# A four-layer graph network on one core: the ten lists that order its engines' work are laid out anew

## The chip, the cores and the metric

The kernel runs on one core of one Trainium2 chip. The metric is the device time of one execution in microseconds (us). The core's engines are TensorE (PE in the profile; its weight loads are PEld), ScalarE (ACT), VectorE (DVE), GpSimd (POOL) and SyncE (SP), which only issues transfers here.

## The reference

The input `x` holds 128 graphs of 64 nodes with 512 features, `adj` one 64 by 64 matrix for each graph. Four layers follow each other; each starts with a layer norm and a relu and adds its result to `x`.

```python
h = jnp.maximum(_layernorm(x, axis=-1), 0.0)
x = x + _L0_gnn_ref(h, adj, W1, b1, gamma, beta, W2, b2)   # hypergraph: H=(adj!=0); 512 -> 1024, layer norm, 1024 -> 512
h = jnp.maximum(_layernorm(x, axis=-1), 0.0)
x = x + _L1_gnn_ref(h, adj, W1, b1, W2, b2, W3, b3)        # three times adj @ (x @ W) + b
h = jnp.maximum(_layernorm(x, axis=-1), 0.0)
x = x + _L2_gnn_ref(h, adj, Wv, bv, aw, ab, Wk, bk)        # attention weights, then sum over k<3 of T^k x @ Wk[k]
h = jnp.maximum(_layernorm(x, axis=-1), 0.0)
x = x + _L3_gnn_ref(h, adj, W)                             # relu([x, adj @ x / deg] @ W^T)
```

All of it is float32.

## The kernel before

**Tiles.** The 8192 rows of `x` are 64 tiles of 128 rows (two graphs each). Four tiles, called slots 0 to 3, make a group; a layer walks through 16 groups, numbered 0 to 15. Layer 0 has its groups 0, 1 and 2 written out, 3 to 14 in a hardware loop and 15 written out; layers 1 to 3 have 0 and 1 written out, 2 to 14 in the loop, and 15 written out.

**Products.** A product of a tile with a 512 by 512 weight is done in halves of float32: `w_hi`, `w_lo` and `col_hi`, `col_lo` (or `row_...`) are a value's rounded part and its rest, and `product` issues three matmuls for each pair of operands (lines L704, L705, L706: hi by hi, lo by hi, hi by lo). ACT makes the hi part with a copy (`copy`, L1006), DVE or POOL the lo part with a subtraction (`lo_of`, L1338 on DVE, L1738 on POOL). Some products of a pair of tiles are done as seven products of quarters in place of eight; their steps are called `p1`, `p2`, `p6`, `p5`, `p7`, `p3`, `p4`, with `c11`, `c12`, `c21`, `c22` putting the result together and `sums`, `sumsplit`, `q1`, `s5` making operands.

**Steps and lists.** The work of a group is cut into steps such as `("tra", 1)`: the name of the step and its slot (or pair). Each of the four computing engines walks through one and the same list of steps and issues, for each, the instructions that are its own share of it; a step that an engine has no share in costs it nothing. Semaphores tie the engines to each other, so that an engine waits within a step until what it reads has been made. So the list sets, on each engine, what stands in front of what; where a step stands too early on an engine it blocks all that is behind it. A step with `_n` belongs to the next group (or the first group of the next layer). The ten lists are `order_hyper`, `order_turn` and `order_seven` (layer 0: groups 0, 1, and 2 to 14), `order_gcn`, `order_diffuse`, `order_mean` (layers 1 to 3) and `last_hyper`, `last_gcn`, `last_diffuse`, `last_mean` (group 15 of each layer, which also begins the next layer). SP has an order of its own, which no list touches.

**Staged weights.** The weights of later layers are loaded and split between the steps. The table `STAGING` says, for a layer and group (-1 is the last), behind which entry of its list which piece comes: `"load6"` is a batch of loads that ACT issues (`load_weights`, L1033, two to four transfers of 256 KB), a number is one piece that is split, ACT making `w_hi<-raw` and POOL `w_lo<-raw`. A load waits until the pieces of the batch before it have left the buffer `raw`, the splits wait until the load has landed.

**Steps that are spoken of below.** `stats` and `norm`: layer norm and relu of a coming tile (on ACT `x_in<-x_in,shift,rstd` or `normed<-...`, L1060). `relu0` (ACT, L1003), `mid` (DVE statistics of 1024 values, L1464) and `midnorm` (ACT, L1139): the inner layer norm of layer 0. `seedb` and `seed`: ACT writes a bias into PSUM before a product adds to it (`ps<-beta_bc`, `ps<-bk_bc`). `tra`, `tr`: PE transposes (L746), ACT and DVE copy them out. `lina`, `linb`, `lin0`: products. `adj0`, `adj1`: products with the adjacency. `hprep`: DVE reads the adjacency (L1369). `sums0`: four additions on DVE (L1416 to L1421). `resid`: POOL adds to the residual (L1831, L1833). In layer 0 the `scaled` copy of a product is L1359 on DVE.

Of the kernel before, what the change touches and what calls it, by code (L numbers as in the profile page):

```python
# [39 lines left out]
def order_hyper():  # L40
    return [
        ("lin1", 0), ("mid", 0), ("adj0", 3), ("lin1", 1), ("mid", 1), ("adj0hi", 3), ("midnorm", 0),
        ("midnorm", 1), ("resid", 0), ("lin1", 2), ("resid", 1), ("tra", 0), ("seedb", 0), ("lin1", 3), ("mid", 2),
        ("tra", 1), ("mid", 3), ("resid", 2), ("seedb", 1), ("midnorm", 2), ("trb", 0), ("lina", 0),
        ("hprep_n", 0), ("lina", 1), ("stats_n", 0), ("hprep_n", 1), ("midnorm", 3), ("tra", 2), ("hprep_n", 2),
        ("trb", 1), ("tra", 3), ("seedb", 2), ("hprep_n", 3), ("resid", 3), ("seedb", 3), ("linb", 0),
        ("binc_n", 0), ("binc_n", 1), ("trb", 2), ("binc_n", 2), ("lina", 2), ("stats_n", 1), ("stats_n", 2),
        ("linb", 1), ("lina", 3), ("stats_n", 3), ("adjb", 0), ("trb", 3), ("norm_n", 0), ("norm_n", 1),
        ("hyp_n", 0), ("binc_n", 3), ("norm_n", 2), ("linb", 2), ("split_n", 0), ("adjb", 1), ("hyp_n", 1),
        ("split_n", 1), ("linb", 3), ("split_n", 2), ("adjb", 2), ("hyp_n", 2), ("adj0_n", 0), ("adj0hi_n", 0),  # L50
        ("adjb", 3), ("hyp_n", 3), ("adj0hi_n", 1), ("deg_n", 0), ("adj0_n", 1), ("adj0_n", 2), ("adj0hi_n", 2),
        ("norm_n", 3), ("deg_n", 1), ("split_n", 3),
    ]

def order_turn():
    return [
        ("resid", 0), ("lin1", 0), ("stats_n", 0), ("adj0", 3), ("mid", 0), ("adj0hi", 3), ("hprep_n", 0),
        ("midnorm", 0), ("lin1", 1), ("mid", 1), ("seedb", 0), ("seedb", 1), ("lin1", 2), ("midnorm", 1),
        ("hprep_n", 1), ("mid", 2), ("tra", 0), ("midnorm", 2), ("lin1", 3), ("tra", 1), ("lina", 0), ("resid", 1),  # L60
        ("mid", 3), ("tra", 2), ("resid", 2), ("trb", 0), ("norm_n", 0), ("stats_n", 1), ("hprep_n", 2),
        ("trb", 1), ("resid", 3), ("hprep_n", 3), ("seedb", 2), ("midnorm", 3), ("binc_n", 0), ("lina", 1),
        ("norm_n", 1), ("binc_n", 1), ("stats_n", 2), ("linb", 0), ("tra", 3), ("lina", 2), ("binc_n", 2),
        ("trb", 2), ("linb", 1), ("seedb", 3), ("norm_n", 2), ("adjb", 0), ("hyp_n", 0), ("stats_n", 3),
        ("binc_n", 3), ("split_n", 0), ("linb", 2), ("norm_n", 3), ("lina", 3), ("trb", 3), ("split_n", 1),
        ("hyp_n", 1), ("adjb", 1), ("adj0hi_n", 0), ("split_n", 2), ("adj0_n", 0), ("adjb", 2), ("linb", 3),
# [1944 lines left out]
```

How the kernel before makes its waits and increments, by code:

```python
        def wait_pair(eng, done, step, layer, g, u, before=0):  # L458
            steps = IN_PAIR[done]
            count = (nq if done in ("products", "copied", "sums") else np_)(layer, g, u)
            eng.wait_ge((s2 if done == "seeded" else sp2)[done],
                        (count - before) * len(steps) + (steps.index(step) + 1 - len(steps) + (done == "products") * 2 * SLOTS))
# [3 lines left out]
        def wait_pair0(eng, done, step, g, u, before=0):  # L467
            steps = {**IN_PAIR, **IN_PAIR0}[done]
            base = 2 * SLOTS if done in ("products", "corners") else 0
            eng.wait_ge((s0 if done in IN_PAIR0 else sp2)[done],
                        (np0(g, u) - before) * len(steps) + (base - len(steps) + steps.index(step) + 1))
# [22 lines left out]
        def wait_split(eng, blocks):  # L495
            by_vector = min(blocks, block_end[0]) // 2
            eng.wait_ge(s["raw_lo"], blocks - by_vector)
            if by_vector:
                eng.wait_ge(s["raw_lo_v"], by_vector)
# [12 lines left out]
        def load_seven(eng, j):  # L513
            if j:
                eng.wait_ge(sw["lo"], 4)
            else:
                wait_split(eng, block_end[0])
                eng.wait_ge(s["column_sums"], 2 * KB)
            for op in ("B11", "B12", "B21", "B22"):
                rows, cols = (op[1] == "2") * 2 * P + j * P, (op[2] == "2") * F
                eng.dma_start(seven_raw(op), w0a[rows:rows + P, cols:cols + F]).then_inc(raw_loaded[SEVEN_RAW[op]], 16)
```

## Time and profile before

| | |
|---|---|
| median of 3 runs | 2593.72 us |
| the three runs | 2591.68, 2593.72, 2595.63 us |
| span of the profiled execution | 2591.5 us |
| PE busy, weight loads (PEld) | 2554.0 us (99%), 2138.6 us (83%) |
| DVE, ACT, POOL busy | 1796.6 us (69%), 1494.4 us (58%), 1637.7 us (63%) |
| mean rate of the transfers | 76 GB/s |
| matmuls | 12770 |

The span runs from the first to the last instruction of one execution; of what lies around it the profile gives no number of its own, and the three timed runs lie 0.2 to 4.1 us above the span. An engine is busy while it executes; the rest is time in which it waited for another engine, for a transfer, or for the issue of an instruction.

### The profile page before, as it was taken

What the parts mean: (1) busy time and instruction counts of PE and PEld (TensorE: products, weight loads), DVE (VectorE), ACT (ScalarE), POOL (GpSimd) and SP (SyncE); (2) the same over time, 40 slices, a digit from 0 to 9 for tenths busy, and PEclk for the clock granted to TensorE, in tenths of its full rate; (3) what the DMA queues carried; (4) which work ended last, traced back from release to release, by engine and by line L of the source; (5) the groups of instructions that cost most, each with busy time, mean ns of one, the idle gap of its engine ahead of it and who ended that gap; (6) DMA issues with size and microseconds to landing.
All of it is one profiled execution on the core that took longest, in us unless ns stands there. A gap on an engine that the chain in (4) does not pass through costs nothing.

```text
span 2591.5 us, 45988 instructions
## 1 busy us (share of the span) xinstructions
PE 2554.0 (99%) x12770; PEld 2138.6 (83%) x12770; DVE 1796.6 (69%) x4137; ACT 1494.4 (58%) x2775; POOL 1637.7 (63%) x2532
## 2 busy tenths in 40 slices
...
GB/s 135 55 60 46 42 38 42 45 39 43 42 43 48 112 68 53 51 53 51 49 51 53 47 80 77 76 87 91 78 98 77 90 86 108 139 137 146 158 136 119
DMA packets 146546, 197.41 MB, mean 76 GB/s; under 512 B 55603, under 2 KB 55603, under 8 KB 146486
## 3 DMA queue, kind: packets, MB, share of 16 engines
...
## 4 chain that ended last, share of the span: by engine, by line
PE 87%; DVE 5%; issue 3%; POOL 2%; DMA 2%; ACT 1%; SPq 1%; DVEq 0%; ACTq 0%; POOLq 0%
PE ps L704 25%; PE ps L706 24%; PE ps L705 24%; PE ps L721 6%; PE ps L746 4%; PE ps L724 2%; DVE stats L1464 1%; DMA adj_in<-adj_t 1%; DVE wide L1359 1%; POOL w_lo L1738 1%; DVE wide L1416 0%; SPq L645 0%; DMA x_res<-out 0%; POOL x_res L1881 0%; POOL row_lo L1738 0%
## 5 line engine op out<-in xcount | busy, mean ns | idle before, releaser
L704 PE MATMUL ps<-w_hi,col_hi 128*128 128x512 f32 x2152 | 858.1, 399 | 4.0 <-DVE w_lo L1338 1.5
L706 PE MATMUL ps<-w_hi,col_lo 128*128 128x512 f32 x2152 | 842.2, 391 | 0.0
L705 PE MATMUL ps<-w_lo,col_hi 128*128 128x512 f32 x2152 | 840.4, 391 | 0.0
L706 PEld LDWEIGHTS ps<-w_hi,col_lo 128*128 128x128 f32 x2152 | 404.8, 188 | 87.9
L704 PEld LDWEIGHTS ps<-w_hi,col_hi 128*128 128x128 f32 x2152 | 405.2, 188 | 82.5 <-issue 3.8
L705 PEld LDWEIGHTS ps<-w_lo,col_hi 128*128 128x128 f32 x2152 | 405.9, 189 | 77.4
L1006 ACT ACTIVATE col_hi<-ps 128x512 fp32r<-128x512 f32 x456 | 258.9, 577 | 177.3 <-PE ps L724 89.8
L1767 POOL TENSOR_TENSOR var_eps<-moments,eps_ln 128x1 f32<-128x1 f32 x256 | 52.6, 205 | 422.1 <-DVE moments L1355 422.0
L704 PE MATMUL ps<-w_hi 128*128 128x512 f32 x736 | 300.5, 408 | 12.3 <-DVE wide L1359 5.5
L706 PE MATMUL ps<-w_hi,w_lo 128*128 128x512 f32 x736 | 288.7, 392 | 0.0
L705 PE MATMUL ps<-w_lo,w_hi 128*128 128x512 f32 x736 | 287.7, 391 | 0.0
L1738 POOL TENSOR_TENSOR row_lo<-normed,row_hi 128x512 fp32r<-128x512 f32 x160 | 207.5, 1297 | 95.5 <-ACT row_hi L1006 94.7
L721 PE MATMUL ps<-adj_both,row_hi 128*128 128x256 f32 x1024 | 247.4, 329 | 0.9 <-DVE deg L1399 0.8
L724 PE MATMUL ps<-adj_both,row_lo 128*128 128x128 f32 x1024 | 228.4, 223 | 0.0
L1338 DVE TENSOR_TENSOR col_lo<-ps,col_hi 128x512 fp32r<-128x512 f32 (+1 forms) x256 | 163.4, 648 | 68.3 <-ACT col_hi L1006 68.2
L721 PEld LDWEIGHTS ps<-adj_both,row_hi 128*128 128x128 f32 x1024 | 193.9, 189 | 10.0 <-issue 3.2
L724 PEld LDWEIGHTS ps<-adj_both,row_lo 128*128 128x128 f32 x1024 | 196.8, 192 | 5.6
L1006 ACT ACTIVATE wide<-ps 128x512 f32<-128x512 f32 (+1 forms) x248 | 133.5, 539 | 109.6 <-PE ps L706 50.8
L1003 ACT ACTIVATE row_hi<-ps 128x512 fp32r<-128x512 f32 x128 | 76.5, 597 | 204.6 <-PE ps L706 204.5
L1342 DVE TENSOR_TENSOR wide<-ps,col_hi 128x512 f32<-128x512 f32 x200 | 137.1, 686 | 76.4 <-ACT col_hi L1006 75.1
L1352 DVE BATCH_NORM_STATS2 stats<-x_in 128x6 f32<-128x512 f32 x256 | 174.9, 683 | 21.6 <-DMA x_in<-out 19.7
L704 PEld LDWEIGHTS ps<-w_hi 128*128 128x128 f32 x736 | 138.7, 188 | 49.7 <-DVE wide L1359 11.1
...
## 6 DMA issues: line engine op xcount, KB each, us to landing
out<-x_res SPq DMA_DIRECT2D x256, 256.0 KB, 2.0
...
x_res<-out SPq DMA_DIRECT2D x128, 256.0 KB, 3.2
...
```

Of the source, the lines that this page charges most:

```text
L704: nc.tensor.matmul(out_ap, lhs_hi, rhs_hi, start=start, stop=False, **checks)
L705: nc.tensor.matmul(out_ap, lhs_hi, rhs_lo, start=False, stop=False, **checks)
L706: return nc.tensor.matmul(out_ap, lhs_lo, rhs_hi, start=False, stop=stop, **checks)
L721: nc.tensor.matmul(at, row_hi[:, t, k * P:(k + 1) * P], adj_both[:, t, :, :].rearrange("p h n -> p (h n)"), start=k % 2 == 0, stop=False, ...
L724: last = nc.tensor.matmul(at[:, 0:P], row_lo[:, t, k * P:(k + 1) * P], adj_hi[:, t, :], start=False, stop=True, skip_group_check=True)
L746: last = nc.tensor.transpose(ps[:, t, 0, k * P:(k + 1) * P], rows[:, k * P:(k + 1) * P], ident[:])
L1003: return nc.scalar.activation(out_ap, in_ap, ACT.Relu)
L1006: return nc.scalar.activation(out_ap, in_ap, ACT.Copy)
L1338: return V.tensor_tensor(out_ap, full, f32(hi), ALU.subtract)
L1342: V.tensor_tensor(blocks(left), halves(t)[0], blocks(f32(col_hi[:, t, :])), ALU.subtract).then_inc(left_done, 1)
L1352: V.bn_stats(stats[:, t, 0:6], x_in[:, t, :]).then_inc(s["stats"], 1)
L1738: return Q.tensor_tensor(out_ap, full, f32(hi), ALU.subtract)
```

## The change

All ten lists hold the same steps as before, in another sequence. The places in `STAGING` are changed as well, since they count entries of the lists. No step has another body, no semaphore or buffer is another, and no instruction comes or goes. Of the diff, a few lines of one list and of the table stand here; the other nine lists are changed in the same manner.

```diff
 def last_diffuse():
     return [
-        ("c11", 1), ("seed", 1), ("p1", 1), ("sj", 1), ("stats_n", 0), ("p2", 1), ("p6", 1), ("s5", 1), ("c11h", 1),
-        ("alpha", 1), ("seed", 0), ("adj1", 0), ("norm_n", 0), ("stats_n", 1), ("p5", 1), ("p7", 1), ("lin0", 1),
-        ("c22", 1), ("stats_n", 2), ("tt", 1), ("seed", 3), ("adj1", 1), ("norm_n", 1), ("p3", 1), ("lin0", 0),
-        ("p4", 1), ("c21", 1), ("seed", 2), ("adj1", 2), ("tr_n", 0), ("adj0", 0), ("adj1", 3), ("lin0", 3),
-        ("stats_n", 3), ("tr_n", 1), ("adj0", 1), ("sums_n", 0), ("lin0", 2), ("adj0", 2), ("norm_n", 2),
-        ("sumsplit_n", 0), ("norm_n", 3), ("adj0", 3), ("tr_n", 2), ("p1_n", 0), ("p2_n", 0),
+        ("seed", 1), ("adj1", 0), ("p1", 1), ("c11", 1), ("sj", 1), ("seed", 0), ("p2", 1), ("seed", 3),
+        ("alpha", 1), ("c11h", 1), ("p6", 1), ("stats_n", 0), ("s5", 1), ("norm_n", 0), ("p5", 1), ("adj1", 1),
+        ("lin0", 0), ("stats_n", 1), ("c22", 1), ("tt", 1), ("p7", 1), ("p3", 1), ("tr_n", 0), ("c21", 1), ("p4", 1),
+        ("adj0", 0), ("norm_n", 1), ("stats_n", 2), ("lin0", 1), ("adj1", 2), ("adj1", 3), ("adj0", 1), ("lin0", 3),
+        ("seed", 2), ("norm_n", 2), ("stats_n", 3), ("tr_n", 1), ("lin0", 2), ("sums_n", 0), ("sumsplit_n", 0),
+        ("tr_n", 2), ("adj0", 2), ("adj0", 3), ("norm_n", 3), ("p1_n", 0), ("p2_n", 0),
     return [
...
-    (1, -1): {9: "load2", 24: 12, 26: 13, 32: 14, 36: 15, 63: "load3", 66: 16, 68: 17},
-    (2, -1): {1: "load5", 5: 20, 8: 21, 12: 22, 14: 23, 19: 24, 22: 25, 31: "load6", 34: 26, 36: 27, 40: 28, 42: 29,
+    (1, -1): {2: "load2", 25: 12, 26: 13, 32: 14, 35: 15, 62: "load3", 64: 16, 65: 17},
+    (2, -1): {0: "load5", 6: 20, 9: 21, 13: 22, 14: 23, 19: 24, 26: 25, 30: "load6", 36: 26, 38: 27, 39: 28, 42: 29,
...
```

Since one line above the lists has gone too, a line of the kernel after is numbered one lower than the same line before (L1033 becomes L1032). What moves on the engines is seen best in three places.

The first is on ACT near the end of layer 2, in `last_diffuse`. The rows here are: the copy of a transpose (`row_hi<-ps` or `col_hi<-ps`), relu of a finished tile (`wide<-ps`, waits `l2_adj0`), the batch of loads `load6` (`DMA raw<-w_t`), the copies of transpose `tr_n` 1 (`wide<-ps 128x256`, `col_hi<-ps 128x256`), the first staged piece behind that load (`w_hi<-raw`, waits `raw_loaded2`), and `norm_n` (`x_in<-x_in,shift,rstd`). Before:

```order
L1006 ACTIVATE row_hi<-normed 128x512 [waits l2_row1]
L1033 DMA raw<-w_t 128x512 [waits w_lo]
L1033 DMA raw<-w_t 128x512 x3
L1006 ACTIVATE wide<-ps 128x256 [waits pair_sums,pair_tr]
L1006 ACTIVATE col_hi<-ps 128x256
L1006 ACTIVATE w_hi<-raw 128x512 [waits raw_loaded2,pair_products]
L1003 ACTIVATE wide<-ps 128x512 [waits l2_adj0]
L1006 ACTIVATE w_hi<-normed 128x512 [waits w_made,pair_products]
L1003 ACTIVATE wide<-ps 128x512 [waits l2_adj0]
L1060 ACTIVATE x_in<-x_in,shift,rstd 128x512 [waits deviation]
```

And now, where `ps<-bk_bc` is `seed` of slot 2 and the first `x_in<-` row behind the loads is `norm_n` of slot 2:

```order
L1005 ACTIVATE row_hi<-normed 128x512 [waits l2_row1]
L1032 DMA raw<-w_t 128x512 [waits w_lo]
L1032 DMA raw<-w_t 128x512 x3
L1002 ACTIVATE wide<-ps 128x512 [waits l2_adj0]
L1005 ACTIVATE ps<-bk_bc 128x512 [waits pair_rowb_lo]
L1059 ACTIVATE x_in<-x_in,shift,rstd 128x512 [waits deviation]
L1005 ACTIVATE wide<-ps 128x256 [waits pair_sums,pair_tr]
L1005 ACTIVATE col_hi<-ps 128x256
L1005 ACTIVATE w_hi<-raw 128x512 [waits raw_loaded2,pair_products]
L1005 ACTIVATE w_hi<-normed 128x512 [waits w_made,pair_products]
L1005 ACTIVATE w_hi<-vecs 128x512 [waits pair_products,pair_sums]
```

`seed` of slot 2, which before stood far ahead of the loads, and `norm_n` of slot 2, which before stood behind the first `w_hi<-raw`, a second `w_hi` copy and two relus, now stand between the loads and the first `w_hi<-raw`.

The second is on ACT in `last_hyper`, the last group of layer 0: `midnorm` 1 is `wide<-wide,shift,rstd`, `relu0` 2 and 3 are `wide<-wide` rows, `norm_n` 0 is `normed<-x_in,shift,rstd`, `seedb` 2 is `ps<-beta_bc`, and the copies of `tra` 1 and `trb` 0 are `col_hi<-ps`. Before:

```order
L1139 ACTIVATE wide<-wide,shift,rstd 128x1024 [waits l0_deviation2]
L1003 ACTIVATE wide<-wide 128x1024 [waits l0_corners]
L1060 ACTIVATE normed<-x_in,shift,rstd 128x512 [waits resid,deviation]
L1006 ACTIVATE ps<-beta_bc 128x512 [waits l0_corners]
L1003 ACTIVATE wide<-wide 128x1024 [waits l0_corners]
L1283 DMA vecs<-b_0 128x512
L1283 DMA vecs<-b_1 128x512
L1006 ACTIVATE col_hi<-ps 128x512 [waits l0_tra]
```

And now:

```order
L1138 ACTIVATE wide<-wide,shift,rstd 128x1024 [waits l0_deviation2]
L1002 ACTIVATE wide<-wide 128x1024 [waits l0_corners]
L547 DMA raw<-w_0 128x512
L1005 ACTIVATE w_hi<-raw 128x512 [waits raw_loaded0]
L1002 ACTIVATE wide<-wide 128x1024 [waits l0_corners]
L1282 DMA vecs<-b_0 128x512
L1282 DMA vecs<-b_1 128x512
L1005 ACTIVATE ps<-beta_bc 128x512 [waits l0_corners]
L1005 ACTIVATE col_hi<-ps 128x512 [waits l0_tra]
L1005 ACTIVATE col_hi<-ps 128x512 [waits l0_lina,l0_trb]
```

`norm_n` 0 has left this piece (it comes after `midnorm` 3 now), and the second `relu0` stands right behind the staged piece.

The third is on DVE at the head of the loop of layer 0 (`order_seven`). The rows are the copy `scaled` of a product (L1359), `adj0hi` (L1403), `c22` of pair 0 (L1441), `hprep_n` 0 (L1369) and the first of the additions of `sums0` (L1416). Before:

```order
L1369 TENSOR_SCALAR inc_t,size<-adj_in 128x128
L471 REGISTER_ALU
L1432 REGISTER_ALU
L1359 SCALAR_TENSOR_TENSOR wide<-ps,deg,vecs 128x512
L1402 ISA
L1403 TENSOR_TENSOR wide<-ps,wide 128x512
L471 REGISTER_ALU
L1441 SCALAR_TENSOR_TENSOR wide<-ps,deg,wide 128x512
L1413 REGISTER_ALU
L1416 TENSOR_TENSOR wide<-wide 128x256
L1417 TENSOR_TENSOR wide<-wide 128x256
```

And now:

```order
L1358 SCALAR_TENSOR_TENSOR wide<-ps,deg,vecs 128x512
L1401 ISA
L1402 TENSOR_TENSOR wide<-ps,wide 128x512
L470 REGISTER_ALU
L1440 SCALAR_TENSOR_TENSOR wide<-ps,deg,wide 128x512
L1365 ISA
L1367 ISA
L1368 TENSOR_SCALAR inc_t,size<-adj_in 128x128
L1412 REGISTER_ALU
L1415 TENSOR_TENSOR wide<-wide 128x256
L1416 TENSOR_TENSOR wide<-wide 128x256
```

`hprep_n` 0 has moved from ahead of the `scaled` copy to right ahead of the additions. Behind the additions the DVE still has `c12`, `c21`, the copy of `q1`, the statistics `mid` 0 and `mid` 1 and then the `scaled` copy of `p6`, as before, with one `hprep_n` among them.

## Rows read from the trace of the kernel before

**Rows 1.** The page: span, and busy time of each engine.

```profile
span 2591.5 us, 45988 instructions
...
PE 2554.0 (99%) x12770; PEld 2138.6 (83%) x12770; DVE 1796.6 (69%) x4137; ACT 1494.4 (58%) x2775; POOL 1637.7 (63%) x2532
```

**Rows 2.** The waits of PE, whole span: us in total, times, longest.

```profile
PE ps L971 <- DVE aw_sum L1705: 7.0, 1, 7.0
PE ps L704 <- DVE wide L1359: 5.5, 13, 0.5
PE ps L704 <- POOL w_lo L1738: 5.0, 5, 2.6
...
PE ps L704 <- ACT wide L1006: 1.1, 1, 1.1
```

**Rows 3.** Stretches: length, busy PE, PEld, DVE, ACT, POOL, then PE's granted clock.

```profile
0.00:50.00 50.00, 35.93 (x155) 29.59 (x156) 39.76 (x90) 28.27 (x46) 39.63 (x66) 1.00 0.44 143
900.00:950.00 50.00, 50.00 (x270) 42.68 (x268) 34.85 (x62) 28.28 (x53) 27.70 (x37) 1.00 0.29 93
2200.00:2250.00 50.00, 46.21 (x204) 37.86 (x205) 32.30 (x74) 32.78 (x65) 41.57 (x60) 0.93 0.42 137
```

**Rows 4.** The timeline of PE, layer 2 to 3: start, us, instruction, idle before.

```profile
2187.24 0.39 PE L704 MATMUL ps<-row_hi,adj_both 128*128 128x512 f32 x1
...
2197.74 0.39 PE L705 MATMUL ps<-row_lo,adj_both 128*128 128x512 f32 x1
2197.97 0.39 PE L706 MATMUL ps<-row_hi,adj_both 128*128 128x512 f32 x1
2201.22 0.66 PE L746 MATMUL ps<-ident,x_in 128*128 128x128 f32 x4 [2.86 <-ACT x_in L1060]
...
2202.37 0.63 PE L706 MATMUL ps<-w_hi,col_lo 128*128 128x512 f32 x1
...
2205.36 0.40 PE L704 MATMUL ps<-w_hi,col_hi 128*128 128x512 f32 x1
...
2209.22 0.76 PE L704 MATMUL ps<-w_hi 128*128 128x512 f32 x1 [2.57 <-POOL w_lo L1738]
```

**Rows 5.** The timeline of ACT, same place; ACTq issues a transfer.

```profile
2189.31 0.60 ACT L1006 ACTIVATE ps<-bk_bc 128x512 f32<-128x512 f32 x1 [0.76 <-DVE row_lo L1338]
...
2192.39 1.79 ACTq L1033 DMA_DIRECT2D raw<-w_t  x4
...
2198.34 0.63 ACT L1006 ACTIVATE w_hi<-raw 128x512 fp32r<-128x512 f32 x1 [3.41 <-DMA raw<-w_t]
...
2200.35 0.81 ACT L1060 ACTIVATE x_in<-x_in,shift,rstd 128x512 f32<-128x512 f32 x1
```

**Rows 6.** The timeline of POOL, same place.

```profile
2189.61 1.30 POOL L1738 TENSOR_TENSOR w_lo<-raw,w_hi 128x512 fp32r<-128x512 f32 x1
...
2204.89 2.96 POOL L1738 TENSOR_TENSOR w_lo<-vecs,w_hi 128x512 fp32r<-128x512 f32 x2
```

**Rows 7.** The timeline of all engines, one pass of layer 0's loop.

```profile
254.73 1.30 POOL L1833 TENSOR_TENSOR x_res<-x_res,vecs 128x512 f32<-128x512 f32 x1
...
255.25 1.06 DVE L1416 TENSOR_TENSOR wide<-wide 128x256 f32<-128x256 f32 x1
...
256.23 0.41 DVE L1417 TENSOR_TENSOR wide<-wide 128x256 f32<-128x256 f32 x1
...
257.36 0.28 DVE L1369 TENSOR_SCALAR_CACHE_REDUCE inc_t<-adj_in 128x128 fp32r<-128x128 f32 x1
...
262.41 0.73 DVE L1359 SCALAR_TENSOR_TENSOR wide<-ps,deg,vecs 128x512 f32<-128x512 f32 x1
```

**Rows 8.** The timeline of all engines, last group of layer 0.

```profile
848.85 0.82 ACT L1060 ACTIVATE normed<-x_in,shift,rstd 128x512 f32<-128x512 f32 x1 [0.43 <-POOL shift L1773]
...
850.09 1.04 ACT L1003 ACTIVATE wide<-wide 128x1024 f32<-128x1024 f32 x1
...
853.31 0.50 PE L704 MATMUL ps<-w_hi,col_hi 128*128 128x512 f32 x1 [1.21 <-DVE col_lo L1338]
```

104 lines of the change are left out of this document (57 added, 47 removed), and 93 rows, old and new, of tables (LEAK, STAGING).

## The prediction

> **What bounds the kernel now.** I read the page first: PE is busy for 2554.0 of 2591.5 us [rows 1], and the change takes no matmul away. So at most 37.5 us, PE's idle time, can be won, and a little more where PE ran at its lower clock. Every other engine has a third of the span to spare. The question at each moved step is therefore only whether PE waits longer or shorter. The waits of PE say where: 7.0 us for the first operand of the attention vectors, at the start of the kernel, which no list moves; 13 waits of about 0.4 us, one in nearly every pass of layer 0's loop; five for a `w_lo` of POOL, 5.0 us together [rows 2]; and one of 2.9 us for `x_in` [rows 4]. The stretches put them in place: 14 us of the idle time lie in the first 50 us, 3.8 us and the only lowered clock (0.93 in the mean) in 2200 to 2250, where layer 2 turns into layer 3, and in layer 1's loop PE is busy for 50.00 of 50 us [rows 3]. The timeline shows what the turn from layer 2 to 3 costs: PE starts a matmul at 2197.97 and the next, a transpose of `x_in`, at 2201.22; from 2202.37 to 2205.36 seven matmuls start 0.427 us apart, where at full pace it is 0.23 (2197.74 to 2197.97); and at 2209.22 it has waited 2.57 us for POOL's `w_lo` [rows 4].
>
> The transfers explain it. ACT issues `load6` at 2192.39, which takes it 1.79 us, then stands 3.41 us at a `w_hi<-raw` until the load has landed, at 2198.34, and only after that copy, two relus and another copy comes `norm_n` 2, at 2200.35, on whose output the transpose waits [rows 5].
>
> **The change part by part.** All sums are made against the profiled span of 2591.5 us; the median lies 2.2 us above it, and I carry the difference over to it at the end.
>
> *Turn from layer 2 to 3* (`last_diffuse`, `STAGING`). Starts of PE beyond its even pace give, for the before: a wait for ACT's `wide` at 2176 (1.1 [rows 2], 1.3 with the pace lost around it), small ones of 0.7 together, 3.0 at the transpose (3.25 from start to start less 0.23), 2.7 at 2209.22: 7.7 us. The two spells of low clock, 2201.9 to 2205.3 and 2208.7 to 2212.2, cost 1.7 and 1.2 by the same count: 2.9 us. Now the after. PE does `p7`, `p3`, `p4` of the last pair earlier, so that `p4` ends near 2183.8 instead of 2187.2 [rows 4], and from there has `adj0` 0, `lin0` 1, `adj1` 2 and 3, `adj0` 1, `lin0` 3, `tr_n` 1: 5 pieces of up to 0.9 us and two of 2.7, so it comes to `lin0` 2 near 2192.6. `load6` is bound by POOL's `w_lo` of the piece before, done at 2190.9 [rows 6], so it is issued at 2190.9 instead of 2192.39. The first rival for PE is `seed` 2, which stands behind it on ACT: 2190.9 + 1.8 (issue) + 0.6 (relu) + 0.6 (the bias, as in [rows 5]) = 2193.8, so PE waits **1.2 us** there. `norm_n` 2 comes next, at 2193.8 to 2194.6, and is there long before its transpose: the wait of 3.0 us is gone. The load lands 5.95 us after its issue as before (2192.39 to 2198.34), so at 2196.85, 1.5 us earlier; `norm_n` 3 stands behind the `w_hi` made from it and behind relus, and I put the wait of its transpose at **1.3**, that for `p6`'s `w_lo`, whose POOL chain (two pieces of 1.5 us each in [rows 6]) starts 1.5 us earlier while PE is some 5 us earlier, at **0.9**, one more piece at **1.0**, and `adj1` 0, now the first thing in the list, at **0.3**: 4.7 us of waits, and 0.4 for smaller ones. That is 7.7 less 5.1 = 2.6 us won. With no single gap of 3 us left I expect the low clock not to come, another 2.9. Together **-5.5 us**; from 0 (each step before it is late, the clock falls as before) to -9 (waits as short as 2 us in all).
>
> What the clock does is the one place where a page speaks beside the rows. 
> *Loop of layer 0* (`order_seven`, 13 passes). PE waits for the `scaled` copy of `p6` at 262.41, which stands on DVE behind a row of work without a gap since 255.25: `sums0`, `hprep`, `c12`, `c21`, `q1`, `mid` 0, `mid` 1 [rows 7]. The list keeps this row and the two `mid`s ahead of the copy. It takes `hprep_n` 0 (0.28 us) from a place where DVE waited anyhow and puts it ahead of `sums0`; against that the first addition took 1.06 us where its equals take 0.41, since it ran beside POOL's addition that ended at 256.03 [rows 7], and started 0.2 later it runs beside it for less. So the wait stays, and gets longer by 0 to 0.3 us: 0.1 x 13 = **+1.3 us** (-1 to +4). For the same slow addition the Trainium skill (GPSIMD Engine Reference, "Specifications") says that GpSimd shares its SBUF interfaces with VectorE where that reads two SBUF inputs; 1.06 against 0.41 us agrees, and by that rule alone an addition moved out from beside POOL would win 0.65 us.
>
> *Last group of layer 0* (`last_hyper`). ACT does `norm_n` 0 (0.82 us at 848.85, after 0.43 of waiting) ahead of `relu0` 3 and of `tra` 1's copy, and PE waits 1.21 us at 853.31 behind these [rows 8]. Without it both come 0.5 to 1.2 us earlier, but a staged copy of 0.6 now stands there: **-0.6 us**.
>
> *The rest.* In the first group (`order_hyper`) ACT gets a bias of 0.6 and a `norm` of 0.8 us ahead of `midnorm` 3, POOL a `stats` of 1 us ahead of `midnorm` 2's: at worst 1.5 us of PE, at best nothing; **+0.5**. The waits at 11, 18.7 and 49 us have nothing moved ahead of them. Turn to the second group and to the seven products (`order_turn`): one short wait less, one more, **-0.3** (+-0.7). Layer 1 has no idle time and none of its steps comes within reach of it: 0. From layer 1 to 2: 0 to 1, **+0.2**. Layer 2's loop changes from one kind of product to another once less in a pass: **-0.4**. Layer 3 and the end: 0.
>
> Sum: -5.5 + 1.3 - 0.6 + 0.5 - 0.3 + 0.2 - 0.4 = **-4.8 us**, 2586.7 on the span and 2588.9 on the median's scale. A measurement of this kernel tells a change from none above 0.2%, 5.2 us: the forecast stands at that edge.
>
> **The rivals.**
> - *The clock falls all the same, or the waits at the turn only move* (chance 0.24). For it: four waits of about 1 us within 12 us remain, each an estimate made by hand. Then -2.6 or less instead of -5.5: 2591.8, up to 2594.
> - *A new wait in layer 0's loop* (0.18), the one that ends slower. `adjb` 3 now stands behind `hyp_n` 3 and `tra` 3 behind `linb` 1, so ACT's and POOL's split of tile 3 and the low part for `linb` 3 come later; the slack there is about 0.1 us for `linb` 3 and 0.5 for `lina` 3 and the first `adj0_n`. Against it: DVE and ACT have gaps there. The rest of the sum is -6.1, so above 0.47 us per pass the kernel is slower, above 0.87 measurably; at 0.8 us x 13 = 10.4 it is 2598.
> - *The wait in layer 0's loop goes* (0.07): the addition's 0.65 us is won back in full, and with it the 0.59 that a pass loses from start to start: -7.6 in place of +1.3, 2580.
> - *Nothing that counts* (0.06): the lists trade idle time that costs nothing, 2593 to 2595.
>
> **How the numbers follow.** The forecast has 0.45; its own range is 2584 to 2593, of which about 0.28 lie below 2588.5 and 0.17 above. With the rivals: faster 0.28 + 0.07 + 0.05 (the first, with luck elsewhere) = 0.40; slower 0.14 of the second and 0.02 elsewhere = 0.16; the same 0.44. The range of 8 in 10 takes the turn from -9 to 0 and the loop up to 0.4 us a pass: 2582 to 2599.
>
> **What would show it.** In the profile after: the wait of 2.9 us for `x_in` is gone and a shorter one, near 1.2, stands for a seed or `lin0` near 2193; `load6` is issued near 2191; no stretch at 2200 to 2250 has a clock below 1.00; 13 waits for DVE's `wide` of 0.4 to 0.7 us remain; a pass of layer 0's loop takes 52.7 to 53.1 us. The prediction is wrong if a pass of the loop changes by over 0.4 us either way, or if ACT's queue at the turn holds a wait that I have missed.

## The result and the profile after

The kernel after takes 2624.81 us (median of 4 runs, 2624.37 to 2625.21); the kernel before takes 2593.72 (median of 3). A fourth execution of the kernel before took 3169.33 us, in a slower state, and is in neither the median nor the ratio. The ratio is 1.0121 (95% interval 1.0109 to 1.0134): 31 us slower, where 4.8 us faster was forecast and 2599 was the top of the range.

The page after, against [rows 1]. The span is 31.4 us longer and PE's busy time only 13.5:

```profile
span 2622.9 us, 45976 instructions
...
PE 2567.5 (98%) x12770; PEld 2139.5 (82%) x12770; DVE 1790.9 (68%) x4137; ACT 1493.2 (57%) x2775; POOL 1642.4 (63%) x2532
```

The waits of PE after, against [rows 2] (us in total, times, longest):

```profile
PE ps L970 <- DVE aw_sum L1704: 7.3, 1, 7.3
PE ps L703 <- POOL row_lo L1737: 5.9, 14, 0.5
PE ps L703 <- DVE wide L1358: 5.3, 13, 0.4
PE ps L703 <- DVE normed L1522: 5.0, 15, 0.6
PE ps L703 <- POOL w_lo L1737: 4.2, 3, 2.4
...
PE ps L745 <- ACT x_in L1059: 3.7, 2, 2.1
PE ps L703 <- DVE row_lo L1337: 2.5, 3, 1.4
PE ps L703 <- DVE col_lo L1337: 2.0, 2, 1.5
PE ps L703 <- ACT ps L1005: 2.0, 1, 2.0
```

Two of these rows, repeated in nearly every group of a layer, had no counterpart: a wait for POOL's `row_lo` 14 times and one for DVE's `normed` 15 times. The list of a layer is walked for groups 0 to 14, so a count of 14 or 15 stands for one place in one list. The stretches after, against [rows 3], show none of that: at the start and in layer 1 they read as before. In 2200 to 2250 PE is busy for 43.36 us (46.21 before) at a clock of 0.97, but PE is 22 us behind by then, so that stretch holds other work than before.

```profile
0.00:50.00 50.00, 35.63 (x153) 29.41 (x154) 40.41 (x93) 27.86 (x45) 40.05 (x68) 1.00 0.46 143
900.00:950.00 50.00, 50.00 (x280) 43.57 (x279) 33.21 (x57) 27.90 (x51) 24.85 (x36) 1.00 0.24 74
2200.00:2250.00 50.00, 43.36 (x192) 34.13 (x191) 33.02 (x66) 30.04 (x61) 44.44 (x63) 0.97 0.37 121
```

Since PE runs the same 12770 matmuls, the same product can be found in both timelines and its start compared. The difference of the starts (after less before) grows like this in the one profiled execution of each (us):

| stretch | forecast | measured |
|---|---|---|
| start to group 1 of layer 0 | +0.5 | +1.2 |
| to group 3 | -0.3 | +2.4 |
| to group 15 (loop of layer 0) | +1.3 | +6.7 |
| to layer 1 (`last_hyper`) | -0.6 | +3.3 |
| layer 1, and to group 1 of layer 2 | +0.2 | +1.3 |
| layer 2 to group 15 | -0.4 | +7.2 |
| turn, to group 1 of layer 3 | -5.5 | -0.3 |
| layer 3 | 0 | +9.6 |
| sum | -4.8 | +31.4 |

**Layer 3, 0.7 us a pass.** The timeline of the kernel after: the step `ag` of slot 2 multiplies `row_lo`, which POOL makes behind the short rows of a norm's statistics; the row of PE ahead of it is the last matmul of `p4`. Then the same rows of the kernel before:

```profile
2443.21 0.19 POOL L1766 TENSOR_TENSOR var_eps<-moments,eps_ln 128x1 f32<-128x1 f32 x1
...
2444.27 1.29 POOL L1737 TENSOR_TENSOR row_lo<-wide,row_hi 128x512 fp32r<-128x512 f32 x1
...
2444.81 0.39 PE L705 MATMUL ps<-w_hi,col_lo 128*128 128x512 f32 x1
2445.69 0.49 PE L703 MATMUL ps<-row_hi,adj_both 128*128 128x512 f32 x1 [0.48 <-POOL row_lo L1737]
```

```profile
2393.83 1.30 POOL L1738 TENSOR_TENSOR row_lo<-wide,row_hi 128x512 fp32r<-128x512 f32 x1
...
2394.87 0.39 PE L706 MATMUL ps<-w_hi,col_lo 128*128 128x512 f32 x1
...
2396.46 0.39 PE L704 MATMUL ps<-row_hi,adj_both 128*128 128x512 f32 x1
```

Before, POOL ended at 2395.13 and PE came at 2396.46: 1.33 us later, and no view of waits shows such a margin. Where PE does wait it starts 0.13 us behind POOL's end (2445.56 to 2445.69), so 1.20 us of it could be used. `order_mean` now has `ag` 2 ahead of `p1` of the next group, a product of 1.36 us, and the margin is gone. That alone would cost some 0.16 us a pass, an estimate from these rows: before, POOL's end lies 0.26 us behind the start of `p4`'s last matmul, 0.13 come on top, and 0.23 is the pace of PE. But `row_lo` is also later: POOL ends it 0.75 us behind that start (0.67 in the mean of eleven passes), since other steps of the list have moved on POOL and ACT. Both together make the wait.

**Layer 2, 0.5 us a pass.** `p4` may write a half of PSUM only when DVE's `c22` (`normed<-ps,normed`) has read it. After, then before:

```profile
1916.45 0.42 DVE L1514 TENSOR_TENSOR vecs<-ps,vecs 128x256 f32<-128x256 f32 x1
...
1916.79 0.68 DVE L1522 TENSOR_TENSOR normed<-ps,normed 128x512 f32<-128x512 f32 x1
...
1917.52 0.50 PE L703 MATMUL ps<-w_hi,col_hi 128*128 128x512 f32 x1 [0.30 <-DVE normed L1522]
```

```profile
1896.93 0.68 DVE L1523 TENSOR_TENSOR normed<-ps,normed 128x512 f32<-128x512 f32 x1
...
1898.40 0.39 PE L704 MATMUL ps<-w_hi,col_hi 128*128 128x512 f32 x1
```

The margin was 0.79 us (1897.61 to 1898.40); `order_diffuse` now has the four additions of `sums` of pair 1, of 0.4 us each, ahead of `c22`.

**Layer 0, 0.49 us a pass** (53.25 for 52.76). It is lost in two places. In the first ACT does `norm` 2 ahead of the copy for `trb` 3, DVE's `col_lo` follows, and `linb` 3 waits, 0.19 us longer from start to start than before:

```profile
457.69 0.80 ACT L1059 ACTIVATE normed<-x_in,shift,rstd 128x512 f32<-128x512 f32 x1
...
458.40 0.57 ACT L1005 ACTIVATE col_hi<-ps 128x512 fp32r<-128x512 f32 x1
...
459.00 0.69 DVE L1337 TENSOR_TENSOR col_lo<-ps,col_hi 128x512 fp32r<-128x512 f32 x1 [1.88 <-ACT col_hi L1005]
...
459.75 0.50 PE L703 MATMUL ps<-w_hi,col_hi 128*128 128x512 f32 x1
```

In the second `p6` of pair 1 starts 0.23 us later, behind DVE's copy of `q1`. The row on DVE that ends in this copy begins with the additions of `sums0`, and the first of them is slow beside POOL's addition of `resid`. In the kernel after:

```profile
472.89 1.29 POOL L1832 TENSOR_TENSOR x_res<-x_res,vecs 128x512 f32<-128x512 f32 x1
...
473.31 1.16 DVE L1415 TENSOR_TENSOR wide<-wide 128x256 f32<-128x256 f32 x1
```

It ends 0.29 us behind POOL's (474.47 and 474.18), as before (256.31 and 256.03 in [rows 7]). So POOL's addition sets when DVE's row goes on; and against the start of PE's `p1` of pair 1 POOL ends it 0.29 us later than before, in the mean of ten passes. Which of the moved steps makes POOL later was not tried.

**The turn.** Of what [rows 4, 5] show, the waits of 3.0 us for `x_in` and of 2.57 for POOL's `w_lo` are gone, and waits of 1.6, 2.0 and 2.1 us have come. The timeline of the kernel after has the middle one, for `seed` 2 behind `load6`:

```profile
2215.99 1.78 ACTq L1032 DMA_DIRECT2D raw<-w_t  x4
2217.82 0.60 ACT L1002 ACTIVATE wide<-ps 128x512 f32<-128x512 f32 x1 [3.21 <-issue]
2218.32 0.60 ACT L1005 ACTIVATE ps<-bk_bc 128x512 f32<-128x512 f32 x1
...
2218.97 0.50 PE L703 MATMUL ps<-w_hi,col_hi 128*128 128x512 f32 x1 [1.98 <-ACT ps L1005]
```

Less the 22.05 us that PE is behind when group 15 begins, `load6` is issued at 2193.9, later than before (2192.39) and not at 2190.9. Behind the 1.98 us the starts of PE are seven times 0.427 us apart (2219.68 to 2222.66), so half pace has not gone either; one spell is left of two.

### The profile page after: what moved, and what is told of

Its sections match the earlier page's. It is cut to its first block, busy times and chain, and to the rows that moved or that the text cites. A ratio compares the mean times of both kernels' runs of the same rounds, so it can differ in the third digit from the quotient of the medians.

```text
span 2622.9 us, 45976 instructions
## 1 busy us (share of the span) xinstructions
PE 2567.5 (98%) x12770; PEld 2139.5 (82%) x12770; DVE 1790.9 (68%) x4137; ACT 1493.2 (57%) x2775; POOL 1642.4 (63%) x2532
## 4 chain that ended last, share of the span: by engine, by line
PE 75%; DVE 9%; issue 6%; POOL 5%; ACT 2%; DMA 1%; DVEq 0%; ACTq 0%; SPq 0%; POOLq 0%
PE ps L703 22%; PE ps L705 21%; PE ps L704 21%; PE ps L720 6%; PE ps L745 3%; PE ps L723 2%; POOL w_lo L1737 1%; DVE stats L1463 1%; POOL row_lo L1737 1%; POOL rstd L1770 1%; DVE wide L1358 1%; DVE wide L1549 1%; DVE wide L1415 1%; DVE beta_bc L1537 0%; ACT row_hi L1005 0%
## 5 line engine op out<-in xcount | busy, mean ns | idle before, releaser
L1737 POOL TENSOR_TENSOR row_lo<-wide,row_hi 128x512 fp32r<-128x512 f32 x96 | 134.2, 1398 | 100.1 <-ACT row_hi L1005 100.1
```

Source lines behind the costliest of these rows:

```text
L1737: return Q.tensor_tensor(out_ap, full, f32(hi), ALU.subtract)
```

## The experiments

All ratios are against the kernel before, run beside each on the same chip, with their 95% interval. The chips differ from run to run, so two kernels are compared by their ratios, or by their traces, and not by their medians. The stretches come from the starts of PE in one profiled execution each.

**One list at a time.** `mean_alone`, `seven_alone`, `last_hyper_alone`, `first_lists_alone`, `gcn_alone`, `turn_alone` are the kernel before with a list of the kernel after (and its rows of `STAGING`):

```diff
 def order_mean():
     return [
-        ("asplit", 0), ("c11", 0), ("tr", 3), ("sums", 1), ("asplit", 1), ("p6", 0), ("asplit", 2), ("c22", 0),
...
+        ("c11", 0), ("asplit", 0), ("tr", 3), ("sums", 1), ("p6", 0), ("c11h", 0), ("asplit", 1), ("asplit", 2),
...
```

> The kernel before with the one list order_mean of the kernel after (layer 3, groups 0 to 14), nothing else. Theory: what layer 3 loses in the kernel after (10.0 us between the first product p6 of group 0 and the end, read from the starts of PE) comes from this list alone, so 2593.7 + 10 = 2604 us, with some 14 waits of PE of 0.5 us for POOL's row_lo. Rival: layer 3 is slower because the layers ahead of it hand it its buffers later or in another phase; then this kernel gains or loses under 3 us and the waits for row_lo are missing.

2601.66 us, 1.0035 (1.0021 to 1.0049). In the trace layer 3 is 8.5 us longer, and the wait of 14 times is there, in a kernel whose first three layers are those of before:

```profile
PE ps L704 <- POOL row_lo L1738: 4.9, 14, 0.6
```

> The kernel before with the one list order_seven of the kernel after (layer 0, groups 2 to 14). Theory: the 6.7 us that layer 0 loses in the kernel after from group 3 to the last (0.48 in each of 11 passes, 1.3 in the first) are made by this list alone: 2600. Rival: the first pass (1.3 us) and part of the others come from the two lists before it, which leave tiles later; then it is 2597 or less.

2599.75 us, 1.0031 (1.0019 to 1.0042); 7.0 us between groups 3 and 15. The list makes them.

> The kernel before with the one list last_hyper of the kernel after. The prediction had -0.6 us. In the kernel after, group 15 of layer 0 up to the start of layer 1 loses 3.3 us: lina 0 gains 0.65, linb 1 and linb 2 wait 0.6 and 1.4 us for col_lo and row_lo of DVE, p2 of pair 1 0.5. Theory: the list does it, ACT standing 4.1 us for a staged weight ahead of the copies that DVE needs: +2.5 to +3.3, 2596.5. Rival: the waits come from the group ahead handing over later in another order; then it is -0.6 as predicted.

2594.97 us, 1.0008 (0.9999 to 1.0017). The stretch up to layer 1 is 2.5 us longer; the whole shows no certain loss.

> The kernel before with order_hyper and order_turn of the kernel after (groups 0 and 1 of layer 0). The prediction had +0.2 for both. In the kernel after, 3.5 us are lost up to the start of group 3: 1.2 by group 1, then p6 of pair 0 waits 2.45 us for POOL's w_lo in place of 0.9. Theory: these two lists make them alone, since the wait is on the row resid, adj0c, sumsplit0 of POOL: +3, 2596.5. Rival: part of it belongs to order_seven, by which the rest of group 2 goes: +1.5 or less.

2594.93 us, 1.0011 (1.0002 to 1.0020); 2.7 us at group 3, of which the loop gives 0.5 back.

> The kernel before with order_gcn of the kernel after and its two rows of STAGING (layer 1, groups 0 to 14). In the kernel after, layer 1 loses 1.6 us in group 1 alone, where PE waits 1.4 us for DVE's row_lo after ACT has issued four loads for 1.8 us (load1) ahead of a bias and relus, and nothing in groups 2 to 14. Theory: the place of load1 makes it: +1.6, 2594. Rival: it comes from where layer 0 hands over: no change.

2595.07 us, 1.0012 (1.0003 to 1.0021). In the trace layer 1 loses 0.5 us in group 1, at the wait expected, which is 0.6 us long here and 1.4 in the kernel after. So the list makes the wait, and its size depends on what stands ahead; that the place of `load1` is the cause was not tried apart.

> The kernel before with the one list last_diffuse of the kernel after and its row of STAGING, so only the turn from layer 2 to layer 3 is laid out anew. The prediction had -5.5 us for it. Theory now: in the kernel after the stretch from the first p6 of group 15 of layer 2 to that of layer 3 is 0.6 us shorter, since the wait of 3.0 us for x_in went and others of 1.6 (x_in of slot 1, behind POOL's statistics), 2.0 (the seed of slot 2 behind load6) and 2.1 us (x_in of slot 3) came; load6 is issued later, not earlier. So 2593 to 2594, within 1.5 us of before. Rival: those waits are made by order_diffuse, which hands this group over in another order, and with the list of before in front of it the turn gains 3 us or more.

2593.47 us, 0.9999 (0.9990 to 1.0008). The turn takes what it took, as expected, and the rival is out; the sizes are others. In the trace -3.0 us at `x_in` of slot 2, -2.6 at POOL's `w_lo` and -1.2 at half pace (seven intervals for thirteen) stand against +4.0 ahead of `tr` 3, +2.0 ahead of `lin0` 2 (the seed), +0.9 ahead of `adj1` 0 and +0.8 ahead of `tr` 0.

**One exchange in the kernel after.** The first two of these settle the larger half of the loss:

```diff
 # after_ag2_back
-        ("ag", 2), ("p1_n", 0), ("mixed", 2), ("fin", 2), ("mixed", 3), ("norm_n", 3), ("tr_n", 2), ("ag", 3),
+        ("p1_n", 0), ("ag", 2), ("mixed", 2), ("fin", 2), ("mixed", 3), ("norm_n", 3), ("tr_n", 2), ("ag", 3),
 # after_c22_back
-        ("sj_n", 0), ("alpha_n", 0), ("score_n", 2), ("p5_n", 0), ("score_n", 3), ("lin0", 3), ("sums_n", 1),
-        ("c22_n", 0), ("c11h_n", 0), ("tr_n", 3), ("adj0", 2), ("p7_n", 0), ("tt_n", 0), ("adj0", 3),
+        ("sj_n", 0), ("alpha_n", 0), ("score_n", 2), ("p5_n", 0), ("score_n", 3), ("lin0", 3), ("c22_n", 0),
+        ("sums_n", 1), ("c11h_n", 0), ("tr_n", 3), ("adj0", 2), ("p7_n", 0), ("tt_n", 0), ("adj0", 3),
```

> The kernel after with one pair of neighbours of order_mean exchanged, so that p1 of the next group stands ahead of ag of slot 2 again. Theory: ag 2 reads row_lo of c11 of pair 1, which POOL ends 0.5 us after PE has come to it; one product of 1.36 us ahead of it covers that. So the 14 waits go and the kernel gains 0.65 x 15 = 9.8 us on the one after: 2615. Rival: POOL or ACT is late as a whole in this layer (its c11h and the norms stand later in their queues), then the wait moves to ag 2 behind p1_n or to the next product and the gain is under 3 us.

2613.49 us, 1.0087 (1.0073 to 1.0101): by the ratios 8.8 us less than the kernel after, by the traces 11.2, of which 9.6 in layer 3. Layer 3 takes what it took before, to 0.03 us, though all other moves of `order_mean` stand. POOL is still late in it (0.71 us behind the start of `p4`'s last matmul), and 0.88 us of margin are left, so that lateness costs nothing without the exchange.

> The kernel after with one pair of neighbours of order_diffuse exchanged, so that c22 of pair 0 stands ahead of the sums of pair 1 again. Theory: PE waits 0.3 to 0.6 us in each of 15 passes of layer 2 for DVE's normed (c22), which frees the PSUM half that p4 writes, and DVE does the four additions of sums (1.6 us) ahead of it; with the exchange the wait goes, 0.46 x 15 = 6.9 us: 2618. Against it stands that the additions are then 0.7 us later and with them POOL's w_lo for p1 of pair 1, which has 1.4 us to spare by the trace. Rival: that wait takes over, and the kernel stays at 2625 or loses.

2615.03 us, 1.0087 (1.0074 to 1.0101): by the ratios 8.8 us less again, by the traces 11.0. From group 1 to 15 layer 2 is now 1.1 us shorter than before; it was 7.2 longer.

> The kernel after with two steps of order_seven put back in their old company: hprep of slot 0 of the next group ahead of s5 (on DVE out of the row ahead of sums0), and norm of slot 2 behind trb 3 (on ACT). Theory: a pass of layer 0's loop loses 0.48 us, half of it (0.24) because trb 3's copy stands behind norm 2 and linb 3 waits for it, half (0.21) because the 0.27 us of hprep delay DVE's copy of q1; both go, so 0.45 x 12 = 5.4 us and most of the 1.3 of the first pass: 2618.5. Rival: the row of additions beside POOL sets it, and hprep makes no difference: then only 3 us come back, 2622.

```diff
-        ("resid", 0), ("p6", 0), ("c11", 0), ("adj0", 3), ("s5", 0), ("adj0hi", 3), ("p5", 0), ("sumsplit0", 1),
-        ("relu0", 0), ("p7", 0), ("relu0", 1), ("c22", 0), ("hprep_n", 0), ("sums0", 1), ("c12", 0), ("hprep_n", 1),
+        ("resid", 0), ("p6", 0), ("c11", 0), ("adj0", 3), ("hprep_n", 0), ("s5", 0), ("adj0hi", 3), ("p5", 0),
+        ("sumsplit0", 1), ("relu0", 0), ("p7", 0), ("relu0", 1), ("c22", 0), ("sums0", 1), ("c12", 0), ("hprep_n", 1),
...
-        ("lina", 3), ("norm_n", 2), ("trb", 3), ("norm_n", 3), ("adjb", 2), ("hyp_n", 2), ("adj0hi_n", 1),
+        ("lina", 3), ("trb", 3), ("norm_n", 2), ("norm_n", 3), ("adjb", 2), ("hyp_n", 2), ("adj0hi_n", 1),
```

2631.13 us, 1.0145 (1.0129 to 1.0160): by the ratios 6 us slower than the kernel after, and a pass takes 53.95 us. `linb` 3 got its 0.19 us back and `p6` 0.23, but a third loss of 1.13 us came, ahead of `p3` 0. The timeline shows `hprep` waiting on DVE for the adjacency's transfer, the copy behind it, and PE:

```profile
475.24 0.29 DVE L1368 TENSOR_SCALAR_CACHE_REDUCE inc_t<-adj_in 128x128 fp32r<-128x128 f32 x1 [2.14 <-DMA adj_in<-adj_t]
...
475.47 0.75 DVE L1358 SCALAR_TENSOR_TENSOR wide<-ps,deg,vecs 128x512 f32<-128x512 f32 x1
...
476.28 0.50 PE L703 MATMUL ps<-w_hi 128*128 128x512 f32 x1 [0.97 <-DVE wide L1358]
```

> The kernel after with hprep of slot 0 of the next group behind the additions of sums0 and c12 in order_seven, and norm of slot 2 behind trb 3. In seven_two_back hprep stood ahead of s5, where DVE waited 2.1 us for the transfer of the adjacency, and PE's p7 waited for the copy behind it. Theory: with hprep out of both places the 0.24 us for linb 3 and the 0.21 for p6 of pair 1 go in each pass: 0.45 x 12 = 5.4, 2619.4. Rival: the row on DVE from hprep to the copy of q1 is as long as before, so only the 0.24 of norm come back: 2622.

2621.96 us, 1.0119 (1.0103 to 1.0134). The median is the rival's figure, but by luck: a pass takes 53.24 us, as in the kernel after (53.25). The 0.19 us for `linb` 3 came back again, and the wait ahead of `p6` got 0.20 longer. The rows of POOL and DVE tell why:

```profile
471.96 1.29 POOL L1832 TENSOR_TENSOR x_res<-x_res,vecs 128x512 f32<-128x512 f32 x1
...
472.17 1.36 DVE L1415 TENSOR_TENSOR wide<-wide 128x256 f32<-128x256 f32 x1
```

With `hprep` gone from ahead of it the addition starts earlier and takes 1.36 us for 1.16; it ends 0.28 us behind POOL's again (473.53 and 473.25). So by these rows `hprep` costs nothing ahead of the additions and 0.20 us behind them. That `norm` 2 makes the wait of `linb` 3 is shown twice, since it went both times; that a pass gains by its going is not shown, since another wait took as much or more each time.

**Could the old wait of layer 0's loop go?** Three kernels on the base of before. `p6_between_mids` exchanges `("mid", 1), ("p6", 1)`; `p6_mids_tra_late` also moves `("tra", 1)` behind `("p4", 1)`; `hprep1_late` takes `hprep` 1 and 2 out of DVE's row:

```diff
-        ("c22", 0), ("sumsplit0", 1), ("p7", 0), ("sums0", 1), ("adj0c", 3), ("p3", 0), ("hprep_n", 1), ("c12", 0),
+        ("c22", 0), ("sumsplit0", 1), ("p7", 0), ("sums0", 1), ("adj0c", 3), ("p3", 0), ("c12", 0),
...
-        ("p6", 1), ("hprep_n", 2), ("resid", 1), ("p5", 1), ("s5", 1), ("relu0", 1), ("seedb", 1), ("c11", 1),
-        ("resid", 2), ("p7", 1), ("midnorm", 0), ("midnorm", 1), ("c22", 1), ("stats_n", 0), ("tra", 0),
+        ("p6", 1), ("resid", 1), ("p5", 1), ("s5", 1), ("relu0", 1), ("seedb", 1), ("c11", 1),
+        ("hprep_n", 1), ("hprep_n", 2), ("resid", 2), ("p7", 1), ("midnorm", 0), ("midnorm", 1), ("c22", 1), ("stats_n", 0), ("tra", 0),
```

> The kernel before with two neighbours of order_seven exchanged: p6 of pair 1 stands between mid 0 and mid 1. Theory: PE waits 0.4 us (0.59 from start to start) in each of 13 passes for DVE's copy of p6, which stands behind both mids (1.4 us each); with one of them behind it the wait goes: 13 x 0.59 = 7.6 us, 2586. What could eat it: midnorm 1 and with it tra 1 come 0.7 us later; by the trace they have over 2 us. Rival: PE then waits for another thing at the same place (the w_lo of POOL, c11) and the kernel stays at 2592 to 2594.

2606.64 us, 1.0053 (1.0040 to 1.0067). The wait went (-0.58 a pass) and `tra` 1 got 1.75 us more; the waits of PE hold it:

```profile
PE ps L746 <- ACT wide L1139: 20.8, 14, 1.6
```

> The kernel before with p6 of pair 1 between mid 0 and mid 1 of order_seven, as in p6_between_mids, and tra of slot 1 moved from right behind tra 0 to behind p4 of pair 1. In p6_between_mids the wait of PE for DVE's copy of p6 went (0.58 us a pass), but tra 1 came to wait up to 1.6 us for midnorm 1. Theory: two products of 1.36 us ahead of tra 1 cover that, and the gain of 0.58 x 13 = 7.5 us stays, less some 0.1 a pass for one more change between kinds of matmul: 2593.1 - 6.5 = 2586.5. Rival: lina 1 or trb 1, which read what tra 1 writes, now wait for ACT's and DVE's copies of it, and the kernel stays within 2 us of before or loses.

2594.32 us, 1.0009 (1.0000 to 1.0018). `tra` 1 no longer waits, but a pass gains nothing (52.78 us for 52.76): 0.36 us come back ahead of `tra` 2, 0.17 behind `tra` 0 and 0.13 in `lina` 0.

> The kernel before with hprep of slots 1 and 2 of the next group moved behind c11 of pair 1 in order_seven, so that nothing of the next group stands in DVE's row from sums0 to the copy of p6. Theory: the row is without a gap for 7.9 us and ends with the copy for which PE waits 0.4 us in each pass; each hprep in it costs 0.20 us, so the wait falls by that: 0.2 x 13 = 2.6 us, 2590. This is the reverse of what the changed order_seven does, where hprep 0 in the row made PE's p6 wait 0.2 longer. Rival: DVE starts the row earlier or later by as much as hprep 1 is worth (it waits for PE in it), and nothing changes: 2592.5.

2592.72 us, 0.9999 (0.9990 to 1.0008). Against PE's `p1` of pair 1 DVE reaches the copy of `q1` 0.13 us earlier and that of `p6` 0.05, in the mean of ten passes. The copy of `q1` now starts 0.14 us behind the end of PE's `p1`, which it reads, so it can hardly come earlier: an explanation of a part, by the rows alone.

**The turn.** `norm2_first` moves `("norm_n", 2)` from behind `("adj0", 2)` to behind `("adj0", 0)`; `load5_early` changes the table alone, and `load5_early_norm2` does both:

```diff
-    (2, 0): {0: "load4", 22: 18, 34: 19},
-    (2, -1): {1: "load5", 5: 20, 8: 21, 12: 22, 14: 23, 19: 24, 22: 25, 31: "load6", 34: 26, 36: 27, 40: 28, 42: 29,
+    (2, 0): {0: "load4", 22: 18, 34: 19, 60: "load5"},
+    (2, -1): {5: 20, 8: 21, 12: 22, 14: 23, 19: 24, 22: 25, 31: "load6", 34: 26, 36: 27, 40: 28, 42: 29,
```

> The kernel before with norm of slot 2 in last_diffuse moved from behind the loads load6 and the staged copy to ahead of adj1 3 and of the loads (places in STAGING counted on by one where needed). Theory: the 3.0 us for which PE waits for x_in at the turn from layer 2 to layer 3 hang on this alone and go; but PE then comes 3 us earlier to p6 of group 0, whose w_lo POOL cannot make earlier, since it hangs on the landing of load6; that wait grows from 2.7 to over 5 us, and only what the lower clock costs is won: 2591 to 2593. Rival, the prediction's: the waits are independent, and 3.0 plus the clock's 2.9 us are won: 2587.5.

2592.83 us, 1.0005 (0.9996 to 1.0014). The timeline shows the exchange of one wait for the other: the transpose of slot 2, which waited 2.86 us for `x_in`, does not wait any more and that of slot 3 waits 0.21, while `w_lo` went from 2.57 to 5.83 [rows 4]:

```profile
2201.55 0.66 PE L746 MATMUL ps<-ident,x_in 128*128 128x128 f32 x4 [0.21 <-ACT x_in L1060]
...
2208.03 0.77 PE L704 MATMUL ps<-w_hi 128*128 128x512 f32 x1 [5.83 <-POOL w_lo L1738]
```

> The kernel before with one batch of loads, load5 (four transfers), issued in group 0 of layer 2, where the buffer is free already, instead of in group 15; no list is changed. Theory: at the turn from layer 2 to 3 it is the row of transfers and pieces (load5, six pieces through ACT and POOL, load6, six more) that bounds, not the place of any one step, as norm2_first showed, where 3.0 us won at x_in came back as 3.3 at POOL's w_lo. With load5 there beforehand ACT does not wait 1.5 us for it nor PE 1.1 us for ACT's copy behind it, the pieces of POOL come up to 2 us earlier and with them load6 and what hangs on it: 3 to 5 us, 2588. Rival: POOL is full from 2178 on and its row, not the load, sets load6: only the 1.3 us at the copy are won, 2591.

2591.71 us, 0.9997 (0.9988 to 1.0006). From group 15 to group 1 of layer 3 the trace is 2.4 us shorter: -1.25 at ACT's copy, -1.80 at `x_in`, and +1.82 at POOL's `w_lo`. `load6` is issued at 2192.49, with PE 1.9 us behind at the start of the stretch: 1.8 us earlier in it, as expected. Yet POOL works without a gap from 2176.10 to past 2212, and the `w_lo` that PE waits for has two additions and three other `w_lo` between it and the first piece of `load6`. So POOL's row, as well as the load, holds the turn.

Of these 2.4 us the whole shows nothing that the timing resolves, and the edit has a price elsewhere: from group 1 to 2 of layer 2 PE loses 1.6 us in the trace. There DVE waits for a tile of `x`, with the four transfers of `load5` issued ahead of it. Before, then here:

```profile
1634.66 0.69 DVE L1352 BATCH_NORM_STATS2 stats<-x_in 128x6 f32<-128x512 f32 x1 [0.82 <-DMA x_in<-out]
```

```profile
1629.49 1.81 ACTq L1033 DMA_DIRECT2D raw<-w_t  x4
...
1637.81 0.70 DVE L1352 BATCH_NORM_STATS2 stats<-x_in 128x6 f32<-128x512 f32 x1 [3.58 <-DMA x_in<-out]
```

> The kernel load5_early with norm of slot 2 ahead of load6 as in norm2_first. Theory: once load6 is earlier, PE's wait for x_in is worth removing, as far as POOL's w_lo behind it is not the end again: 1 to 2 us more, 2586.5. Rival: the w_lo takes it back in full, as it did in norm2_first: the same as load5_early.

2591.84 us, 0.9995 (0.9986 to 1.0004), with 1.5 us won in the stretch and again 5.83 us at the `w_lo`: the rival. Here too DVE waits longer for that tile (2.55 us), and group 1 of layer 2 loses 0.6.

**Do the parts add up?** `rest_alone` is the kernel after with both exchanges of above and with `order_hyper`, `order_turn`, `order_seven`, `order_gcn` and `last_hyper` as before; `rest_hprep1_late` adds the edit of `hprep1_late`.

> The kernel after with all that was found put back: ag 2 behind p1 in order_mean, c22 ahead of sums in order_diffuse, and order_hyper, order_turn, order_seven, order_gcn and last_hyper (with their rows of STAGING) as before. Theory: the parts add up, and what is left of the change (order_diffuse and order_mean with one exchange each, last_gcn, last_diffuse, last_mean) gains 1 us in layer 2's loop, 1.5 at the turn to layer 3 and nothing elsewhere: 2590.5. Rival: the parts hang together, and what is left is still 3 us or more slower than before.

2592.29 us, 1.0000 (0.9991 to 1.0009), span 2590.1. What is left of the change costs nothing and gains at most 1.4 us, in the trace. The loss is in what was put back.

> The kernel rest_alone with hprep of slots 1 and 2 moved as in hprep1_late. Theory: both gains add up, 2.5 + 2.6: 2588, below before and after. Rival: one of them gives the other's back, 2591 or more.

2592.05 us, 1.0000 (0.9991 to 1.0009). No version was found that beats the kernel before beyond its interval.

## Why the prediction was wrong

- **Layer 3 and the end: 0.** This step failed most, at +9.6: a term put at nothing. The margin of `ag` 2 was 1.33 us, the list moved the step forward by one product of 1.36 and made POOL's `row_lo` 0.4 later. The rows that I worked from are waits; where there is none they do not tell how near one is. That the exchange is needed for the loss `after_ag2_back` shows; that it would cost only a part of it without POOL's lateness is read from the rows and was not run.
- **Layer 2's loop: -0.4.** It measured +7.2. I had counted changes between kinds of matmul and not the half of PSUM that `c22` frees for `p4`; its margin was 0.79 us and 1.6 us of additions were put ahead. Shown by `after_c22_back`.
- **Loop of layer 0: +1.3.** The direction was right; the size was 6.7, and a pass is 0.49 us longer, past the 0.4 that I had named as a sign of being wrong. The wait for the copy of `p6` stayed, as said (13 of 0.4 us). The rival of a new wait at `linb` 3 came true, at 0.2 us a pass and by another neighbour than I named, `norm` 2. A second new wait, 0.23 us a pass ahead of `p6`, I had not seen. I had the moved `hprep` as its possible price, and an addition that runs beside POOL for less if it starts later; beside POOL's the addition ends 0.28 us behind it, started sooner or later, so `hprep` ahead of it was free, and what counts is POOL's addition, 0.29 us later against PE.
- **Last group of layer 0: -0.6.** The wait of 1.21 us, which is that of `lina` 1, lost 0.65 us as predicted, in size and place. Further on, ahead of `trb` 3 and the second `adjb`, PE waits for DVE's `col_lo` and `row_lo` (0.6 and 1.4 us), which I had not followed: in sum +3.3 in the kernel after, +2.5 by the list alone.
- **First lists: +0.2 in sum.** Measured 3.5, of which the two lists alone make 2.7; `p6` 0 of group 2 waits 2.45 us for POOL's `w_lo`, 0.79 before.
- **Layer 1 and on to layer 2: 0 and +0.2.** Measured 1.3, by one wait of 1.4 us in group 1; `order_gcn` alone makes 0.5 of it.
- **Turn from layer 2 to 3: -5.5.** -0.3, and nothing by itself (`turn_alone`). The wait of 3.0 us went and the one for the seed came, 2.0 for my 1.2. The waits of the turn come to about 7.5 us where I had 5.1. `load6` at 2190.9 was a wrong term: POOL's piece ahead of it is later, since POOL's own steps have moved too. And the waits were priced as independent: `norm2_first` shows that the 3.0 us come back at `w_lo`.
- **The clock: -2.9, within the -5.5.** I had it stay up with no gap of 3 us left, though the second spell in [rows 4] stood behind a wait of 2.57 us. It fell once in the kernel after, behind 1.98 us of waiting, at a cost of 1.4 us (seven times 0.200), and not behind 2.06 us at 2230.19. The page TensorE: Matmul & The Clock Gate ("Part 1: The HAM clock gate") of the Trainium skill, by which the clock follows how busy PE has been, bears on it. The trace agrees in so far as each fall stands behind a wait; that 2.06 us brought none is not explained. The rival that the clock falls all the same, or that the waits at the turn only move, came true. Whether several waits close together did it, as that rival's second form has it, the runs do not show: the wait ahead of the 1.98 us was one of 1.61, 12.6 us earlier.

The rival of a slower kernel had a chance of 0.18 and 2598 us: it had one loop in mind, and three lost.
